# Five places for records, constants loaded later, and a later gating of the summed outputs, in a recurrent layer with mixture-of-experts gate on one core

**Profile.** The page is one execution under the profiler, slowest core; times in us unless marked ns, Lnnn a source line. Parts: engine busy times, 40 slices in busy tenths (PEclk is TensorE's granted clock), DMA queues, the critical chain, the costliest instruction groups (busy, mean ns, idle before and its releaser), DMA issues.

```text
span 1194.8 us, 17261 instructions
## 1 busy us (share of the span) xinstructions
PE 931.8 (78%) x3893; PEld 708.1 (59%) x3893; DVE 1071.3 (90%) x3292; ACT 461.8 (39%) x1181; POOL 917.9 (77%) x921
## 2 busy tenths in 40 slices
PE   6879888413435999999999999999999952888871
PEld 2434444213424788888888888888787841556550
DVE  3779999999949999999999999999999999889985
ACT  5568767500002333333333333333233310877761
POOL 3756766567723898888888898888888887988873
PEclk9879989655768899999999999999999975688875
DMA  5565666474233566666666666666666552565322
GB/s 163 176 217 190 202 209 198 160 222 123 98 93 101 164 211 202 207 201 198 186 207 206 205 208 199 196 197 196 199 197 201 164 142 40 156 169 159 94 65 62
DMA packets 238101, 202.66 MB, mean 170 GB/s; under 512 B 140433, under 2 KB 216081, under 8 KB 238033
## 3 DMA queue, kind: packets, MB, share of 16 engines
q1 hardware_dynamic: 160992, 82.83, 26.2%
q10 hardware_dynamic: 70224, 100.49, 25.7%
q0 software_dynamic: 6816, 18.69, 4.6%
HBM read 139.44 MB, written 62.54 MB: 169 GB/s over the span
## 4 chain that ended last, share of the span: by engine, by line
PE 34%; DVE 21%; DMA 18%; POOL 11%; issue 7%; SPq 4%; ACT 2%; another core or an unknown queue 1%; ACTq 1%; POOLq 0%; DVEq 0%
PE psF L1007 20%; DMA work<-xs_d 12%; PE psA L996 10%; DMA rec_d<-work 6%; POOL prod_a L362 3%; POOL prod_q L379 3%; DVE obh L1308 2%; DVE ubuf L1324 2%; DVE prod_a L1317 2%; PE psT L984 2%; SPq L387 2%; DVE state L1349 1%; DVE outer L1334 1%; DVE prod_a L1342 1%
## 5 line engine op out<-in xcount | busy, mean ns | idle before, releaser
L362 POOL TENSOR_TENSOR prod_a<-state,rbh 128x512 f32<-128x512 f32 x203 | 258.1, 1272 | 118.6 <-DVE state L1382 80.8
L996 PE MATMUL psA<-xT,wts 128*128 128x256 f32 x1248 | 279.4, 382 | 16.6 <-ACT work L789 15.8
L1007 PE MATMUL psF<-wts,work 128*128 128x256 f32 x1248 | 277.5, 381 | 0.0
L996 PEld LDWEIGHTS psA<-xT,wts 128*128 128x128 f32 x1248 | 238.0, 191 | 51.6 <-ACT work L789 17.7
L1007 PEld LDWEIGHTS psF<-wts,work 128*128 128x128 f32 x1248 | 235.3, 191 | 30.8
L379 POOL TENSOR_TENSOR prod_q<-state,rbh 128x512 f32<-128x512 f32 x178 | 225.8, 1269 | 0.0
L1308 DVE TENSOR_REDUCE obh<-prod_q 128x16 f32<-128x272 f32 x480 | 204.5, 427 | 0.0
L789 ACT ACTIVATE work<-psA,b_sb 128x256 f32<-128x256 f32 x312 | 130.7, 470 | 173.5 <-PE psA L996 152.4
L800 ACT ACTIVATE work<-psF,work 128x256 f32<-128x256 f32 x78 | 36.9, 473 | 209.8 <-PE psF L1007 200.9
L1371 DVE TENSOR_REDUCE ubuf<-prod_a 128x16 f32<-128x272 f32 x203 | 87.4, 431 | 27.9 <-POOL prod_a L362 27.8
L535 POOL TENSOR_TENSOR rinv<-ssm,neghalf 128x16 f32<-128x16 f32 x32 | 96.7, 3022 | 2.7
(11 more groups left out here) (194 smaller groups left out, 1582.4 us busy)
## 6 DMA issues: line engine op xcount, KB each, us to landing
wts<-in_L_ffn_W_dram ACTq DMA_DIRECT2D x78, 1024.0 KB
rec_d<-work SPq DMA_DIRECT2D x32, 768.0 KB
rbh<-rec_d SPq DMA_DIRECT2D x32, 768.0 KB, 5.3
xs_d<-zero SPq DMA_DIRECT2D x26, 387.0 KB, 9.2
work<-xs_d ACTq DMA_DIRECT2D x39, 258.0 KB
wts<-y_d ACTq DMA_DIRECT2D x16, 512.0 KB, 5.8
x_acc<-in_L_attn_x_dram SPq DMA_DIRECT2D x32, 128.0 KB
o_d<-obh SPq DMA_DIRECT2D x32, 128.0 KB, 8.9
```

The costliest lines, as they stand in the source:

```text
L362: eng.tensor_tensor(prod_a[:, n, 1:3, :, 0:HD], state[:, g % SR, :, :].unsqueeze(1).broadcast_to(wide), rows.unsqueeze(2).broadcast_to(wid ...
L996: mm = pe.matmul(psA[m // 2 % 2][:, m % 2 * MT:(m % 2 + 1) * MT], w1_sb[v][:, c, m * P:(m + 1) * P], xgT[:, c, :], start=(c == 0), stop=(c ...
L1007: mm = pe.matmul(psF[q][:, 0:D], hT[:, m, q * P:(q + 1) * P], w2_sb[v][:, m, :], start=(m == 0), stop=(m == FC - 1))
```

**Old kernel.**

- time, median of 3 runs (lowest, highest): 1195.7 us (1194.93, 1200.22)
- the profiled execution's own time: 1196.54 us
- its span in the trace: 1194.8 us
- DVE busy: 1071.3 us (90%)
- PE busy: 931.8 us (78%)
- Pool busy: 917.9 us (77%)
- ACT busy: 461.8 us (39%)
- chain of work that ended last: PE 34%, DVE 21%, DMA 18%, Pool 11%, issue 7%

**Task.**

```python
# x: (8, 512, 256), 16 heads of 16; xn = layernorm(x)
q, k = silu(xn @ Wq), l2_norm(silu(xn @ Wk))        # per head
v, log_f = xn @ Wv, log_sigmoid(xn @ Wf1 @ Wf2)
a = k * -sigmoid(xn @ Wgamma) * exp(log_f)
def step(S, inp):                                   # 512 steps, S: (8, 16, 16, 16)
    S = S * exp(gk)[..., None]
    sab = einsum('bhk,bhkv->bhv', a, S)
    S = S + k[..., None] * (sab + v)[..., None, :]
    return S, einsum('bhk,bhkv->bhv', q, S)
s = layernorm_w(o * sigmoid(xn @ Wog1 @ Wog2)) @ Wo # norm_w, no bias
# gate: 8 experts, top 2 of softmax(xn @ Wg + bg), weights renormalized
y_e = gelu(xn @ W1[e] + b1[e]) @ W2[e] + b2[e]      # 256 -> 1024 -> 256
g = silu(layernorm(sum_e cw_e * y_e) * gamma + beta)
out = x + s * g
```

**Patch.**

- `RS` 4 to 5: five places for records; the buffers `f2` and `ksq` move from `work` to `wts` (free at that time).
- The first tile's square sums, scaling and record come ahead of `in_stats(2)` on VectorE, later ones are ordered alike.
- SyncE issues the constants (output weight, norms, biases) behind the fourth record's store instead of ahead of the first; chunks 1 and 2 are read back one record later; the 26 zero stores go with tiles 6 to 31 instead of 0 to 25.
- The gating of chunks 4 and 5, which holds TensorE's sums, goes from pair 47 and 55 to pair 52 and 55, each behind all four groups of sums; TensorE no longer waits for a gating before a group.
- The transposed gate weights and the experts' second bias are held four times over on 128 partitions, with a factor 0.25, in place of 32 partitions.
- The places of Pool's indirect stores are computed with a step of 15.7 and a lag of 6 instead of 14.9 and 12.

```diff
-RS = 4
+RS = 5
-LATER = 7
-LAND0, LAND_STEP, LAND_LAG = 390.0, 14.9, 12.0
+LAND0, LAND_STEP, LAND_LAG = 390.0, 15.7, 6.0
...
-        b2_sb = sb("b2_sb", [4 * E, 4, D])
+        b2_sb = sb("b2_sb", [P, 4, D])
...
-        f2 = work[:, o1 + 4 * D:o1 + 6 * D].rearrange("p (u n) -> p u n", u=2)
-        ksq = work[:, o1 + 6 * D:o1 + 8 * D].rearrange("p (u n) -> p u n", u=2)
+        f2 = wts[:, 0:2 * D].rearrange("p (u n) -> p u n", u=2)
+        ksq = wts[:, 2 * D:4 * D].rearrange("p (u n) -> p u n", u=2)
...
+        def gate_after(c):
+            if c * RING in SUMMED:
+                return SUMS[1] + 4 + 3 * (c - SUMS[0] // NP)
+            return (c + 1) * NP + GATED
...
-            sp.dma_start(wo_sb[:, :, :], ...).then_inc(s_c, 16)
...
+            def load_constants():
+                sp.dma_start(wo_sb[:, :, :], ...).then_inc(s_c, 16)
...
             for n in range(NT):
                 spill(n)
-                if n < RB:
-                    sp.wait_ge(s_recd[n % RS], 16)
-                    load_chunk(n, n)
-                if n < ZN:
-                    sp.dma_start(xs_z[n], zero[:, :]).then_inc(s_zero, 16)
+                c = 0 if n == 0 else n - 1 if n >= 2 else RB
+                if c < RB:
+                    sp.wait_ge(s_recd[c % RS], 16)
+                    load_chunk(c, c)
+                if n == RB:
+                    load_constants()
+                if n >= NT - ZN:
+                    sp.dma_start(xs_z[n - NT + ZN], zero[:, :]).then_inc(s_zero, 16)
                 if n == NT // 2:
                     sp.wait_ge(s_b2z, 1)
-                    for v in range(4):
-                        sp.dma_start(b2_sb[v * E:(v + 1) * E, v, :], b2).then_inc(s_c, 16)
+                    for v in range(P // E):
+                        sp.dma_start(b2_sb[v * E:(v + 1) * E, v % 4, :], b2).then_inc(s_c, 16)
...
+            act.wait_ge(s_dense, 2)
+            act.activation(dense4.rearrange("p n (r k) -> p n r k", r=4), ..., ACT.Copy).then_inc(s_dense4, 1)
...
-            pe.wait_ge(s_dense, 2)
+            pe.wait_ge(s_dense4, 1)
             for n in range(NT // 4):
-                mm = pe.transpose(psA[n // 4][0:4 * E, n % 4 * P:(n % 4 + 1) * P],
-                                  dense[:, 4 * n:4 * n + 4, :].rearrange("p t e -> p (t e)"), ident[:, :])
+                mm = pe.transpose(psA[n // 4][:, n % 4 * P:(n % 4 + 1) * P], dense4[:, n, :], ident[:, :])
...
                 pe.wait_ge(s_q, 2 * (4 * m + 3) + 1)
-                for c in range(SHARED - 1):
-                    if SUMS[0] < (c + 1) * NP and (c + 1) * NP + LATER < 4 * m + 4 and SUMMED.stop > c * RING:
-                        pe.wait_ge(s_og, c + 1)
...
-                    if 0 < c <= SHARED and n == (LATER if (c - 1) * RING in SUMMED else GATED):
-                        dve.wait_ge(s_o, summed(c * RING - 1))
-                        if (c - 1) * RING in SUMMED:
-                            dve.wait_ge(s_ro, (min(c * RING, SUMMED.stop) - SUMMED.start) // NP + 1)
-                        gate_outputs(dve, c - 1)
+                    for done in range(max(0, c - 2), min(c, SHARED)):
+                        if gate_after(done) == c * NP + n:
+                            dve.wait_ge(s_o, summed((done + 1) * RING - 1))
+                            if done * RING in SUMMED:
+                                dve.wait_ge(s_ro, (SUMS[1] - SUMS[0]) // 4)
+                            gate_outputs(dve, done)
...
             for n in range(HEAD):
-                if n + 2 < len(STATS):
+                square_sums(n)
+                if 0 < n < len(STATS) - 2:
                     in_stats(n + 2)
-                square_sums(n)
                 if n + 1 < HEAD:
                     scale_k(n)
                     scale_a(n)
+                if n == 0:
+                    in_stats(n + 2)
```

More of the change, by code:

```diff
@@ L116, in build @@
         rec = work[:, 0:RS * H * REC].rearrange("p (u h c) -> p u h c", u=RS, h=H)
-        o1 = RS * H * REC
-        f2 = work[:, o1 + 4 * D:o1 + 6 * D].rearrange("p (u n) -> p u n", u=2)
-        ksq = work[:, o1 + 6 * D:o1 + 8 * D].rearrange("p (u n) -> p u n", u=2)
+        f2 = wts[:, 0:2 * D].rearrange("p (u n) -> p u n", u=2)
+        ksq = wts[:, 2 * D:4 * D].rearrange("p (u n) -> p u n", u=2)
         ss = sb("ss", [P, 2, H])
@@ L176, in build @@
         home_a = psB[1][:, 4 * HD + HD * HD:4 * HD + HD * HD + NP * HD].rearrange("p (n k) -> p n k", n=NP)
+        dense4 = gT[:, :, :, :].rearrange("p u c n -> p (u c n)").rearrange("p (n r) -> p n r", r=P)
         expd = gT[:, 0, 0, :].rearrange("p (t e) -> p t e", e=E)
@@ L182, in build @@
         dense = gw[:, 3, :, :]
-        denseT = w_kq[0:4 * E, :, :].rearrange("p c n -> p (c n)").rearrange("p (n t) -> p n t", t=P)
+        denseT = w_kq[:, :, :].rearrange("p c n -> p (c n)").rearrange("p (n t) -> p n t", t=P)
         f_on = work[:, 0:FR * D].rearrange("p (u d) -> p u d", u=FR)
@@ L230, in build @@
         s_dense = sem("s_dense")
+        s_dense4 = sem("s_dense4")
         s_dT = sem("s_dT")
@@ L303, in build @@
         w2_v = w2.rearrange("e (m p) n -> e p m n", p=P)
-        N_W, N_C = 10, 12
+        N_W, N_C = 10, 8 + P // E
         block = ctx.enter_context(nc.Block())
@@ L401, in _ @@
                 load_x(g)
[L402 to L406, removed]
-                for c in range(KC):
-                    sp.dma_start(gb[:, v, c:c + 1], vec.rearrange("(p a) -> p a", a=1)[c * P:(c + 1) * P]).then_inc(s_c, 16)
+            def load_constants():
+                sp.dma_start(wo_sb[:, :, :], wo.rearrange("(c p) n -> p c n", p=P)).then_inc(s_c, 16)
+                for c in range(KC):
+                    sp.dma_start(nw[:, c:c + 1], norm_w.rearrange("(p a) -> p a", a=1)[c * P:(c + 1) * P]).then_inc(s_c, 16)
+                sp.dma_start(b1_rows[:, :], b1.rearrange("e (m p) -> (e m) p", p=P)).then_inc(s_c, 16)
+                for v, vec in enumerate((gamma, beta)):
+                    for c in range(KC):
+                        sp.dma_start(gb[:, v, c:c + 1], vec.rearrange("(p a) -> p a", a=1)[c * P:(c + 1) * P]).then_inc(s_c, 16)
             sp.wait_ge(s_pool0, 4)
@@ L764, in _ @@
             act.wait_ge(s_slot, 2)
+            act.wait_ge(s_dense, 2)
+            act.activation(dense4.rearrange("p n (r k) -> p n r k", r=4),
+                           dense.rearrange("p (n t) e -> p n (t e)", t=4).unsqueeze(2).broadcast_to([P, NT // 4, 4, 4 * E]),
+                           ACT.Copy).then_inc(s_dense4, 1)
             act.wait_ge(s_rec, NT)
             for u in range(RS):
-                act.wait_ge(s_recd[u], 16 * (NT // RS))
+                act.wait_ge(s_recd[u], 16 * ((NT - 1 - u) // RS + 1))
             def expert_of(t):
@@ L809, in _ @@
             for n in range(2):
-                act.activation(denseT[:, 4 * n:4 * n + 4, :], psA[n][0:4 * E, :].rearrange("p (n t) -> p n t", t=P),
-                               ACT.Copy).then_inc(s_dTs, 1)
+                act.activation(denseT[:, 4 * n:4 * n + 4, :], psA[n][:, :].rearrange("p (n t) -> p n t", t=P),
+                               ACT.Copy, scale=0.25).then_inc(s_dTs, 1)
             for t in range(2):
@@ L1399, in chunk @@
                         route()
-                    if 0 < c <= SHARED and n == (LATER if (c - 1) * RING in SUMMED else GATED):
-                        dve.wait_ge(s_o, summed(c * RING - 1))
-                        if (c - 1) * RING in SUMMED:
-                            dve.wait_ge(s_ro, (min(c * RING, SUMMED.stop) - SUMMED.start) // NP + 1)
-                        gate_outputs(dve, c - 1)
+                    for done in range(max(0, c - 2), min(c, SHARED)):
[4 more added lines that the diff above has]
+                            gate_outputs(dve, done)
                     if c * NP + n == SUMS[0]:
                         for r in range(RS):
-                            dve.wait_ge(s_recd[r], 16 * (NT // RS))
+                            dve.wait_ge(s_recd[r], 16 * ((NT - 1 - r) // RS + 1))
                         dve.memset(q_rows[:, 0::2, :, HD], 0.0).then_inc(s_pad, 1)
```

**Estimate beforehand.** The prediction took VectorE, running the recurrence pair by pair, to bound the kernel almost throughout. Its terms, 6 (start) + 5 (woven stage) + 14 (gating) - 1 (experts' stores) = 24 us, gave 1172 us, range 1161 to 1186.

**Effect.** The kernel now needs 2.1% less time.

The changed kernel takes 1171.0 us (median of 10 runs, 1166.5 to 1176.6) against 1197.7 us for the kernel before (10 runs, 1193.2 to 1201.9): a ratio of 0.9785, 95% interval 0.9757 to 0.9813. The predicted time was 1172 us. As will be seen, the sum held, but its largest term did not.

What follows compares the result with a forecast made beforehand.

Steps and rivals of the forecast that it cites:

- the sum: Whole kernel: 6 + 5 + 14 - 1 = 24 us won, for a time of 1172 us.
- its largest term: First gating: moved five pairs later, behind all TensorE's sums, 14 of VectorE's 17.8 us wait gone, rest left or moved.
- The start: Before the first pair: with sums first and constants later, the recurrence begins about 6 us earlier than 46.94 us.
- The fifth record place: Woven stage: fifth place and zero stores six tiles later take nearly all of the 6.1 us wait, say 5 us.
- The later stores of the experts' results: Ahead of the output stage: last store about six pairs later, fits narrowly in 45 us; 1 us given back.
- The rival that had them hold up the stage by 20 us: Gating wait moves whole, late stores delay output stage some 20 us, 11 us won at start: about 1205 us; slower 0.04.

**Why the sum was right and its terms were not.**

- **The outcome.** The kernel became 26.7 us faster because VectorE, which runs the recurrence in order and sets the end, waits less. In the profiled executions (25.4 us apart) the gain lies in three stages: 5.0 us ahead of the first pair; 10.8 us in pairs 0 to 28, 9.7 of them in the first eight; 7.0 us in the output stage, with 0.3 behind it. The stretch around the gating (pairs 28 to 49), which was to bring over half, brought 1.6 us (5.8 to 6.3 in four other executions with the new gating), and the stage between gave 0.6 us.
- **The start came out near its size at the first pair (6 us forecast, from earlier square sums and from constants loaded later).** The first record's store went out at 26.69 us instead of 30.88 and pair 0 began 5.0 us earlier. How much of that reaches the end is open: with the old start put back pair 8 came 4.9 us later, but the time rose by only 1.3 us, from 1171.0 to 1172.4, which is within the noise.
- **The fifth record place was under-sized (5 us forecast, most of one wait of 6.1 us).** The mechanism was as said: ScalarE waited for a place whose store had not landed, VectorE for ScalarE. The term was put at the one long wait, 6.1 us; the pairs 0 to 28 gave 10.8 us, as VectorE's shorter waits for Pool's factors went too (6.1 us in five waits before, 1.5 us in two after). With four places alone put back the kernel took 1181.0 us instead of 1171.0, and pairs 0 to 8 took 55.3 us instead of 47.0.
- **The step that failed is the gating (14 of 17.8 us forecast as gone).** The 17.8 us of VectorE's wait at the first gating were taken as a cost of the place where the gating stood. That place only showed a hold-up that lies elsewhere: while Pool issues its second round of indirect stores (those that scatter the tokens), the semaphore increments of TensorE, and then VectorE's own, are counted late, up to 23 us. The gating waits for TensorE's third group of sums, so it stood still for the whole hold-up; with the gating five pairs on, VectorE ran into the same hold-up in its own waits, one by one, and pairs 46 to 49 took 28.1 us instead of 32.8. With the old gating put back the kernel took 1177.6 us instead of 1171.0, so the move is worth some 6.6 us by the medians, though the runs of the two overlap. With a pause of 9.6 us among the stores the hold-up went, those pairs took 14.6 us, and the time fell to 1162.1 us. So the time that the prediction counted on was there (18.2 us in those pairs against the kernel before, 7.5 of them lost again right behind), but breaking up the stores frees it, and moving the gating does so only in part. "I take 14 as gone" rested on a wait whose releaser the trace does not name; such a wait may not be priced by the instruction that shows it.
- **The output stage was not priced at all.** The prediction mentions neither the second bias nor the gate weights. With both on 128 partitions the stage took 150.9 us instead of 157.9, and 160.2 with 32 rows put back; VectorE's wait for the output projection fell from 9.0 to 0.9 us. At the end, 32 rows put back cost only 2.6 us (1173.6 instead of 1171.0). Two things change on TensorE. Its granted clock in the first pairs of the stage is 0.94 (0.81 in two other executions) instead of 0.60. And at the lower clock level two bias matmuls with the four behind them take 2.56 us instead of 3.15. The Trainium skill says in "TensorE: Matmul & The Clock Gate", section "Why this matters for your kernels", that a single matmul with 32 rows of contraction takes as long as one with 128. The trace agrees for the records by themselves: the first pair of bias matmuls took 1.19 us with 32 rows and with 128. It is the stream in which matmuls of 32 and of 128 rows alternate that runs slower. What part of the stage's 7 us each of the two brought is not shown.
- **The later stores of the experts' results (1 us back forecast) cost nothing that shows.** 18.9 us were left between the last store and the output stage's first step, from 44.7. The rival that had them hold up the stage by 20 us did not come about.
- **So the sum was right by cancelling, which is luck.** In the profiled executions some 12 us too much at the gating (8 in others) stand against 6 us too little in the first 28 pairs and 7 us in the output stage that no term had. By the medians, put back one by one, the four record places cost 10.0 us, the old gating 6.6, the 32 rows 2.6 and the old start 1.3, together 20.5 of the 26.7; these figures carry the spread of the runs, and the rest is not assigned. The range held the time; the argument for its middle did not hold.

**What to carry to other kernels.**

When a wait has no named releaser, look at what else runs at that time, and whether the awaited instruction had ended long before: moving the waiting instruction may move the wait more than it removes it, and a short pause in what causes it may be worth more (here 1162.1 us against 1171.0). In a stage where TensorE works in bursts, compare the granted clock and the time from one group of matmuls to the next, and not only their count: an edit that left the number of matmuls as it was took 7 us off a stage that VectorE bounds. Where one chain sets the end, put the starts of its steps in two traces into one table: it shows where a change acted, and here it showed that a sum which came out right had its largest term wrong. Several executions in that table show which differences are noise.

**What the runs showed of the hardware that was not expected.**

- Semaphore increments of the compute engines can be counted late, in all seven executions without the pause, while Pool issues indirect stores back to back (one each 1.26 us at the pace that prevails): TensorE's third group of sums 18 to 23 us after its matmuls ended, and VectorE's own, as far as they are recorded, at spacings of about 1.4 us late in the round, where each is counted some 10 ns after its instruction otherwise. The stores' packets ended 1.1 to 1.8 us after each issue in that round, so the data were not late. With one pause of 9.6 us in the round TensorE's third and fourth increments came at once, and VectorE had no such wait. What holds the increments up is not shown; that TensorE's fetch of instructions starts it is unlikely, as in one execution a fetch 19 us earlier left it where it was. Whether a pause elsewhere, or a slower pace of the stores, does the same was not tried.
- Bias matmuls on 32 of 128 partitions went with a granted clock of 0.60 and 0.63 in the first pairs of the output stage, those on 128 partitions with 0.94 or 0.81, whether TensorE had idled 12.7 or 28.3 us ahead of the 32 rows, and after 28.9 us ahead of the 128. The two levels show in the changed kernel in the same four matmuls: 1.71 us from their first start to the next one's (992.82 to 994.53) at a granted clock of 0.50, 0.87 us (995.30 to 996.17) at 1.00. The Trainium skill's page "TensorE: Matmul & The Clock Gate", section "The HAM clock gate", has two levels, 1.2 and 2.4 GHz, and the trace agrees with their ratio.
- Matmuls of 32 rows that alternate with matmuls of 128 rows cost more than their own records tell: two and four of them took 3.15 us at the lower clock level, against 2.56 us where all six had 128 rows.
